# Trainium2 transformer kernel: a new order of the same instructions on four engines, new owners for the shared elementwise steps, new PSUM banks

## The diff under test

No function body changes. What changes are the two tables and the order of the calls on TensorE, ScalarE, GpSimd and VectorE; the order of the DMA issues stays. All of `HOMES` is drawn anew. In `BY`, these steps move:

| step | to VectorE | from VectorE to its usual engine | usual engine |
|---|---|---|---|
| `w_hi`, rounding the attention weights | 1, 4, 9 | 0, 8 | ScalarE |
| `w_lo`, their rest | none | 1, 4 | GpSimd |
| `chunk`, rounding the expert weights | 3 | 0, 4, 7 | ScalarE |
| `piece`, their rest | 3, 11, 20 | 5, 6, 9, 14, 17, 18, 21 | GpSimd |
| `probs` | 4, 17, 31 | 13, 15, 16 | GpSimd |
| `t`, copy of transposed probabilities | 4, 7, 10, 12, 14, 21, 23, 26, 27 | 6, 8, 11, 20, 25, 29, 31 | ScalarE |
| `v`, copy of the values | 3, 7 | none | ScalarE |
| `h_hi`, rounding the hidden activations | 0, 5, 8, 20 | 7 | ScalarE |
| `h_lo`, their rest | 0, 3, 13, 18, 20 | 7, 8, 9, 10, 14, 15, 16 | GpSimd |
| `outer`, second half of an outer product | 0, 2 | none | GpSimd |

The start of the lists, and the part around the linear attention:

```diff
 # TensorE
             transpose_y(0, 0)
             project_qk(0)
+            warm(2)
+            scores(0)
             project_v(0, 0)
             project_v(0, 1)
             project_qk(1)
-            scores(0)
             project_qk(2)
...
+            lin_queries_across(0)
+            lin_state(0, 0, 0)
             gate_map(17)
-            down(12)
-            down(13)
-            lin_cumulate(0)
-            down(14)
+            lin_state(0, 0, 1)
+            lin_state(0, 1, 0)
             down(15)
+            lin_state(0, 1, 1)
             down(16)
             down(17)
+            lin_sum(0, 0)
             transpose_back(2, 1)
-            lin_state(0, 0, 0)
-            lin_queries_across(0)
-            lin_state(0, 0, 1)
-            lin_state(0, 1, 0)
-            lin_state(0, 1, 1)
             lin_cross(0)
...
             lin_cumulate(1)
+            transpose_y(3, 0)
+            route(1, 0)
+            up_a(18)
+            up_b(18)
             lin_state(1, 0, 0)
             lin_state(1, 0, 1)
 # GpSimd
             inverse_stds(0, 0, "y")
+            w_lo(1)
+            w_lo(4)
             w_lo(5)
             w_lo(7)
-            w_lo(8)
 # VectorE
-            w_hi(0)
+            stat_vars(0, 0, "y")
+            make_y(0, 0)
+            w_hi(1)
             w_lo(0)
-            stat_vars(0, 0, "y")
-            w_lo(1)
-            make_y(0, 0)
             yT_lo(0, 0)
+            qk_lo(0)
+            w_hi(3)
             w_lo(2)
-            w_hi(3)
+            maxima(0)
...
+            lin_queries(0)
             lin_outer(0, 0)
+            lin_outer2(0, 0)
+            lin_outer(0, 1)
+            lin_attend(0, 0, 0)
+            prod(17)
+            lin_attend(0, 0, 1)
+            weigh(17)
+            lin_attend(0, 1, 0)
+            h_lo(17)
+            lin_attend(0, 1, 1)
+            lin_fold(0, 1)
             stat_rows(2, 1, "branch")
```

More of the change, by code:

```diff
@@ L135 @@
[L135 to L147, removed]
@@ L753, in _ @@
+            project_qk(6)
             transpose_probs(3)
             transpose_probs(4)
-            project_qk(5)
+            scores(4)
+            mix(0)
+            mix(1)
             transpose_probs(5)
-            project_qk(6)
-            scores(4)
             scores(5)
+            mix(2)
+            project_qk(7)
+            transpose_y(0, 1)
+            project_out(0)
             transpose_probs(6)
-            transpose_y(0, 1)
-            project_qk(7)
-            mix(1)
@@ L764, in _ @@
             transpose_probs(7)
-            scores(6)
-            mix(2)
+            project_out(1)
+            project_qk(8)
             project_v(1, 0)
             transpose_probs(8)
+            scores(6)
             transpose_probs(9)
+            project_v(1, 1)
+            project_out(2)
+            mix(3)
+            mix(4)
             scores(7)
-            project_out(0)
-            project_qk(8)
             transpose_probs(10)
             transpose_probs(11)
-            project_out(1)
@@ L776, in _ @@
-            mix(3)
-            mix(4)
-            project_out(2)
+            transpose_probs(12)
             project_qk(9)
-            transpose_probs(12)
-            scores(8)
-            mix(5)
+            fold_gate()
             project_out(3)
             transpose_probs(13)
+            scores(8)
+            scores(9)
+            mix(5)
+            project_qk(10)
+            transpose_probs(14)
             project_out(4)
-            transpose_probs(14)
-            project_v(1, 1)
+            project_qk(11)
@@ L812, in _ @@
             transpose_probs(21)
+            scores(13)
+            project_out(8)
+            transpose_probs(22)
             project_qk(14)
-            transpose_probs(22)
-            project_v(1, 3)
-            scores(13)
             project_qk(15)
+            project_out(9)
             transpose_probs(23)
             transpose_probs(24)
-            project_out(8)
+            scores(14)
             transpose_y(1, 0)
             mix(10)
-            scores(14)
+            mix(11)
+            route(0, 0)
+            up_a(0)
             transpose_probs(25)
-            up_a(0)
-            route(0, 0)
-            project_out(9)
-            scores(15)
-            mix(11)
-            mix(12)
+            up_b(0)
             project_out(10)
-            project_out(11)
+            up_a(1)
             transpose_probs(26)
             transpose_probs(27)
-            up_a(1)
+            up_b(1)
+            project_out(11)
+            scores(15)
+            mix(12)
+            mix(13)
+            up_a(2)
             transpose_probs(28)
-            up_b(0)
-            up_b(1)
             transpose_probs(29)
-            up_a(2)
             project_out(12)
+            up_b(2)
+            gates_across(0, 0)
+            project_out(13)
             up_a(3)
-            gates_across(0, 0)
-            mix(13)
-            mix(14)
+            up_b(3)
+            up_a(4)
             transpose_probs(30)
-            project_out(13)
-            up_b(2)
             transpose_probs(31)
@@ L851, in _ @@
             gate_map(2)
-            up_b(3)
+            mix(14)
+            mix(15)
+            up_b(4)
             project_out(14)
             gate_map(3)
-            mix(15)
-            up_a(4)
-            up_b(4)
+            gate_map(4)
             project_out(15)
-            gate_map(4)
             up_a(5)
+            down(0)
             transpose_back(1, 1)
             up_a(6)
+            down(1)
+            down(2)
             up_b(5)
-            down(0)
             up_a(7)
+            gate_map(5)
             up_b(6)
-            gate_map(5)
-            down(1)
-            up_a(8)
             gate_map(6)
             up_b(7)
+            up_a(8)
             transpose_y(1, 1)
-            down(2)
             down(3)
-            route(0, 1)
             up_b(8)
             gate_map(7)
+            route(0, 1)
+            down(4)
             up_a(9)
             up_b(9)
+            gate_map(8)
+            down(5)
+            down(6)
+            up_b(10)
             up_a(10)
-            gate_map(8)
-            down(4)
-            down(5)
-            up_b(10)
+            up_a(11)
+            down(7)
             gates_across(0, 1)
-            down(6)
-            up_a(11)
-            gate_map(10)
-            down(7)
-            up_b(11)
-            gate_map(11)
             down(8)
             up_a(12)
+            gate_map(10)
             transpose_back(2, 0)
+            up_b(11)
+            up_b(12)
+            gate_map(11)
             gate_map(12)
-            gate_map(13)
-            up_b(12)
             up_a(13)
@@ L977, in _ @@
             down(18)
+            up_b(26)
+            up_b(27)
+            down_bias(0)
+            gates_across(1, 1)
             down(19)
-            gates_across(1, 1)
             down(20)
@@ L1164, in _ @@
             exps(3)
+            exps(4)
             qk_hi(4)
-            exps(4)
+            exps(5)
             t_copy(1)
-            exps(5)
             t_copy(2)
-            o_hi(0)
             exps(6)
-            t_copy(4)
+            w_hi(8)
+            split_chunk(0)
             qk_hi(5)
             exps(7)
-            w_hi(9)
+            o_hi(0)
+            o_hi(1)
             t_copy(5)
+            exps(8)
             qk_hi(6)
-            exps(8)
             exps(9)
+            yT_hi(0, 1)
+            qk_hi(7)
             exps(10)
-            yT_hi(0, 1)
-            o_hi(1)
-            t_copy(7)
-            qk_hi(7)
+            t_copy(6)
             exps(11)
+            o_hi(2)
+            t_copy(8)
+            qk_hi(8)
+            t_copy(9)
             split_chunk(2)
             exps(12)
+            o_hi(3)
+            o_hi(4)
+            v_copy(1, 1)
             exps(13)
-            o_hi(2)
-            t_copy(9)
-            qk_hi(8)
             exps(14)
+            t_copy(11)
+            qk_hi(9)
+            t_copy(13)
             exps(15)
-            o_hi(3)
-            t_copy(10)
-            o_hi(4)
-            qk_hi(9)
-            t_copy(12)
-            exps(16)
-            o_hi(5)
-            exps(17)
-            t_copy(13)
-            v_copy(1, 1)
-            t_copy(14)
-            qk_hi(10)
-            t_copy(15)
-            split_chunk(3)
-            o_hi(6)
-            exps(18)
             fold_take()
             split_proj()
+            exps(16)
+            exps(17)
+            o_hi(5)
+            qk_hi(10)
+            exps(18)
+            t_copy(15)
+            v_copy(1, 2)
+            exps(19)
+            o_hi(6)
+            qk_hi(11)
+            split_chunk(4)
+            split_small(0)
             o_hi(7)
+            exps(20)
             t_copy(16)
-            exps(19)
-            split_chunk(5)
+            qk_hi(12)
             make_outT(1, 0)
```

(336 more changed lines are left out.)

403 lines of the change are left out of this document (189 added, 214 removed), and 45 rows, old and new, of tables (BY, HOMES).

## The computation

```python
x = x + _layernorm(_L0_attn_ref(_layernorm(x), w_qkv, w_out, b_out))      # softmax attention, 16 heads of 64
x = x + _layernorm(_L0_ffn_ref(_layernorm(x), ...))                       # shared + 8 experts, hidden 256, top 2
x = x + _layernorm(_L1_attn_ref(_layernorm(x), Wq, Wk, Wv, Wo, gw, sw))   # gated linear attention, 16 heads of 8
x = x + _layernorm(_L1_ffn_ref(_layernorm(x), ...))                       # shared + 16 experts, inter 64, top 2

# _L1_attn_ref, the core:
KV = jnp.einsum('blhd,blhe->blhde', K, V)
Gc = (jnp.exp(jnp.clip(jnp.cumsum(jnp.log(g), axis=1), -30.0, 30.0)) + 1e-06)[..., None]
S = jnp.cumsum(KV * R / Gc, axis=1) * Gc
out = jnp.einsum('blhd,blhde->blhe', Q, S).reshape(B, L, D)
return out @ Wo.T
# both _ffn_ref, the core: silu(x @ w1) * (x @ w2), times the gate of the expert, @ w3; all experts are computed
```

## Where the time went without the edit

| | |
|---|---|
| time, median of 3 | 185.96 us (185.62 to 202.48) |
| profiled execution: time, and span of its slowest core | 185.84 us, 184.0 us |
| spans of the 8 cores | 182.9 to 184.0 us |
| TensorE (PE) busy | 167.2 us, 91% |
| TensorE weight loads (PEld) busy | 140.4 us, 76% |
| VectorE (DVE) busy | 162.0 us, 88% |
| ScalarE (ACT) busy | 123.4 us, 67% |
| GpSimd (POOL) busy | 100.7 us, 55% |
| chain that ended last, share of TensorE, VectorE, ScalarE, GpSimd | 65%, 13%, 6%, 5% |

### One profiled run, no edit

How to read it: one execution, slowest core, us unless ns; L and a number is a source line. 1 busy time by engine, 2 the same in 40 slices (tenths; PEclk the granted TensorE clock), 3 DMA queues, 4 the chain that set the end, 5 groups by cost and what they waited for, 6 DMA issues and landing times.

```text
span 184.0 us, 4026 instructions; the slowest of 8 cores (182.9 to 184.0 us)
## 1 busy us (share of the span) xinstructions
PE 167.2 (91%) x1286; PEld 140.4 (76%) x1286; DVE 162.0 (88%) x498; ACT 123.4 (67%) x319; POOL 100.7 (55%) x134
## 2 busy tenths in 40 slices
PE   7789999999999999999999999997876996879880
PEld 6568787778798778888899999995462595868770
DVE  1479989997989999999998999998998889789995
ACT  2177999997999999993743535580140388998630
POOL 1117976865398687959454006504626626635751
PEclk9999999999999999999999999999998799999998
DMA  4895910005631003400000000000000000000001
GB/s 94 142 356 170 265 45 2 4 2 162 187 114 55 4 0 124 138 0 0 4 0 5 0 2 0 4 0 0 0 4 0 2 0 0 4 0 0 4 0 57
DMA packets 4164, 8.96 MB, mean 49 GB/s; under 512 B 432, under 2 KB 2096, under 8 KB 4144
## 3 DMA queue, kind: packets, MB, share of 16 engines
q1 hardware_dynamic: 3568, 8.45, 15.5%
q10 hardware_dynamic: 576, 0.26, 0.5%
HBM read 8.45 MB, written 0.26 MB: 47 GB/s over the span
## 4 chain that ended last, share of the span: by engine, by line
PE 65%; DVE 13%; ACT 6%; POOL 5%; issue 4%; DMA 4%; POOLq 0%; SPq 0%; DVEq 0%; ACTq 0%
PE bank L178 17%; PE bank L173 10%; PE bank L570 8%; PE bank L557 7%; PE bank L539 5%; PE bank L657 5%; DMA raw<-in_w_qkv 4%; PE bank L705 4%; DVE h L1854 2%; PE bank L665 2%; POOL probs L1392 2%; DVE neg_max L1649 1%; ACT silu L1066 1%; ACT b_part L1076 1%; DVE hw_lo L1842 1%
## 5 line engine op out<-in xcount | busy, mean ns | idle before, releaser
L1392 POOL TENSOR_SCALAR probs<-probs,inv_sum 128x256 f32<-128x256 f32 x58 | 29.7, 528 | 11.4 <-DVE inv_sum L1654 11.3
L173 PE MATMUL bank<-yT_hi,up_hi 128*128 128x256 f32 x108 | 31.7, 294 | 1.7 <-ACT silu L1066 1.7
L1028 ACT ACTIVATE probs<-bank,neg_max 128x256 f32<-128x256 f32 x64 | 30.1, 494 | 2.0 <-DVE neg_max L1649 1.8
L178 PE MATMUL bank<-yT_lo,up_hi 128*128 128x256 f32 x108 | 30.3, 280 | 0.0
L178 PE MATMUL bank<-yT_hi,up_lo 128*128 128x256 f32 x108 | 30.1, 279 | 0.0
L173 PEld LDWEIGHTS bank<-yT_hi,up_hi 128*128 128x128 f32 x108 | 20.4, 188 | 2.8 <-ACT silu L1066 1.9
L1649 DVE TENSOR_REDUCE neg_max<-bank 128x2 f32<-128x512 f32 x32 | 21.4, 679 | 1.0 <-PE bank L539 0.9
L178 PEld LDWEIGHTS bank<-yT_hi,up_lo 128*128 128x128 f32 x108 | 20.4, 189 | 0.0
L178 PEld LDWEIGHTS bank<-yT_lo,up_hi 128*128 128x128 f32 x108 | 20.3, 188 | 0.0
L1141 ACT ACTIVATE hw_hi<-h 128x512 fp32r<-128x512 f32 (+1 forms) x24 | 14.6, 614 | 8.1 <-DVE h L1854 6.6
L1366 POOL TENSOR_TENSOR rstd_branch<-var_eps,const 128x2 f32<-128x2 f32 x8 | 6.7, 838 | 23.6 <-DVE var_eps L1550 23.6
(11 more groups left out here) (224 smaller groups left out, 516.3 us busy)
## 6 DMA issues: line engine op xcount, KB each, us to landing
raw<-in_w SPq DMA_DIRECT2D x9, 576.0 KB, 4.0
raw<-in_w_qkv SPq DMA_DIRECT2D x4, 256.0 KB, 8.0
raw<-in_w_out SPq DMA_DIRECT2D x1, 512.0 KB, 7.9
small<-in_small SPq DMA_DIRECT2D x1, 431.0 KB, 8.2
raw<-in_w_qkv SPq DMA_DIRECT2D x2, 192.0 KB, 7.7
const<-in_const SPq DMA_DIRECT2D x1, 269.0 KB, 7.5
x<-in_x SPq DMA_DIRECT2D x2, 128.0 KB, 5.8
out<-x SPq DMA_DIRECT2D x2, 64.0 KB, 1.6
```

The lines of the kernel that those rows point to most:

```text
L173: pe.matmul(out, wh, xh, start=start, stop=False)
L178: ins = pe.matmul(out, lhs, rhs, start=False, stop=(stop and i == 1))
L1028: ins = act.activation(probs[:, u % 4, q * N:(q + 1) * N], at("score", u)[:, q * N:(q + 1) * N], ACT.Exp, bias=neg_max[:, u % 4, q:q + 1], ...
L1392: ins = pool.tensor_scalar(v, v, inv_sum[:, u % 4, q:q + 1], 1.0, ALU.mult, ALU.mult)
```

## Expected

TensorE was taken to bound the kernel, so only its idle time could be recovered: 1.2 + 0.9 + 0.2 + 0.1 = 2.4 us off 185.96, hence 183.6 us, with a range of 180.8 to 186.5 us.

## On the chip

Slower: a run takes 3.4% more time than it did.

The changed kernel takes 192.18 us (median of 10), the kernel before 185.9 us (median of 10). The ratio is 1.034, with a 95% interval of 1.031 to 1.038: slower, where 183.6 us had been forecast. Some executions of either kernel (4 of 10 before, 1 of 10 after) took 202 to 209 us with a lower granted clock on some cores, and the ratios here leave them out. The profiled execution's spans run from 187.2 to 190.1 us over the cores; before they ran from 182.9 to 184.0 us.

What follows compares the result with a forecast made beforehand.

Steps and rivals of the forecast that it cites:

- TensorE bounds the kernel: Whole kernel: TensorE busy 167.2 of 184.0 us, without idle time in the first expert layer, so almost no gain there.
- Two outer products move from GpSimd to VectorE: Linear attention: two of four outer products take 0.68 us on VectorE instead of 1.19 us on GpSimd, made back to back.
- 1.2 of the 3.15 us from 127 to 140 us: Where the streams' linear attention starts: 1.2 us of TensorE's 3.15 us idle time was forecast as recovered.
- 0.9 of the 3.28 us from 153 to 165 us: Where the second router stands in the way: 0.9 us of TensorE's 3.28 us idle time was forecast as recovered.
- The strongest way to the other side: Expert weights and hidden activations released late by GpSimd's splits: four delays of 0.5 us, 188.0 us, at worst near 190.
- Slower by over 2%: Whole kernel: the outcome of a time more than 2% above the kernel before, given a chance of 0.08.
- Head and tail: Head: two weight rests to GpSimd, VectorE sooner at the first maxima, 0.2 us net; tail, the closing layernorms, 0.1 us.

## Afterwards

### Why the prediction was wrong

**The main cause.** The new order brings TensorE's waits together around 132 to 139 us, its granted clock falls from 2.4 to 1.2 GHz, and it stays there until 150 us, and on four of the eight cores again for about 3 us from 163 us on (on two more in part). With small idle matmuls in those two gaps, and nothing else changed, the kernel takes 186.65 instead of 192.18 us, 0.3% over the kernel before (0.15 to 0.5%). Stream 1 still enters its linear attention as late as without them. In the kernel before, 17 such matmuls change nothing (185.98 against 186.29 us). So 5.5 of the 6.3 us are the clock's, and about 0.5 us (0.3 to 0.9) are left for everything else that the change did.

By the Trainium skill, page "TensorE: Matmul & The Clock Gate", section "HAM oscillation — how this bites in real kernels", a wait for a DMA behind each block of matmuls, in its example some 3 to 5 us long, puts the clock back to half rate every time. By that rule, the trace agrees as to the fall (0.52 from 136 to 150 us), but here no single wait is longer than 1.63 us: four of 0.53, 0.47, 1.63 and 0.47 us lie within 5 us. The section "Terms" of the page puts the penalty at about the throttled time times one minus the clock ratio; as an estimate that is (14 + 3) * 0.5 = 8.5 us here, above the 5.5 us measured, and the measurement decides; TensorE was not busy in all of that time (10.52 of 14 us).

**TensorE bounds the kernel, so the attention and the first expert layer can give nothing.** Right as to gains. But this stretch could lose, and on some cores it did. The second layernorm's output of stream 0 is transposed at 118.8 us, before at 118.5, yet with 12 matmuls fewer ahead of it. From 100 to 110 us TensorE is busy for 10.00 of 10.00 us in both kernels, but from 110 to 118 us it is now busy for 6.83 of 8.00 us on cores 0, 4 and 6, where before it was busy for all 8.00. That one wait of 1.17 us is most of the 1.4 us by which idle time grew on the slowest core.

**Two outer products move from GpSimd to VectorE, at 0.68 instead of 1.19 us, and stream 0's linear attention gains by it.** Right as far as it goes: they take 0.68 us there, and that stream's output projection starts 2.4 us sooner. How much of this is the owners' and how much the order's was not separated. (The 128x512 product was called half a bank; it is half of the outer product of one tile.)

**Of TensorE's idle time, 1.2 of the 3.15 us from 127 to 140 us and 0.9 of the 3.28 us from 153 to 165 us were put down as recovered.** This step failed, for two reasons: in place of its gain of 2.1 us the kernel lost 6.3 us in all. First, it followed one stream. VectorE turns to stream 1's statistics only after stream 0's products, at 133.1 instead of 127.4 us, and TensorE keeps that stream's last three expert steps between and behind stream 0's prefix sums: stream 1 enters its linear attention at 137.6 instead of 131.9 us, and the work that had covered its layernorm has been spent. The idle time from 127 to 140 us stayed what it was, 3.23 against 3.15 us. From 153 to 165 us it did fall, to 2.48 us, but that is no proof of the 0.9 us, as other work lies in that window now: the transposition that opens stream 1's second expert layer is at 161.1 instead of 156.4 us, behind a wait of 1.74 us. Second, the step priced idle time at its own length and put the clock at nothing, and the clock cost 5.5 us. The kernel before already had a mean granted clock of 0.87 in the window from 140 to 153 us, which lies between the two that the sum was drawn from.

**The strongest way to the other side was that GpSimd's longer splits release weights and hidden activations late, for 188 to 190 us.** The direction was right, and the mechanism is there once instead of four times: the wait of 1.17 us in the first expert layer is for hidden activations that VectorE makes late behind two of GpSimd's splits. It is not the main cause: with all of those splits in place but the gaps filled the kernel takes 186.65 us. Slower by over 2% had been given a chance of 0.08, which left out that idle time can also grow dearer where it is.

**Head and tail, 0.3 us in all.** Too small to tell from the rest.

**What stays open.** Whether the order between 118 and 156 us could be mended alone was tried by exchanging that stretch between the two kernels, both ways. All three such kernels took 194 to 197 us, through waits at the seams, so they price nothing. The kernel before with only the new stretch, with the owners and banks of its steps, repeats the wait of 1.63 us and has a mean clock of 0.55 over the next 14 us, which shows that this stretch suffices for the fall. That the place of stream 1's expert steps within it is what matters is read from the timelines and was not tried by itself.

### What to carry to other kernels

When a schedule is changed, compare the granted clock window by window before looking for slower instructions: the same sum of idle time can cost little beyond itself when it is spread (3.15 us, and behind it about 3 us at half clock on four of the eight cores, whose removal gained nothing that could be measured) and several microseconds more when it is gathered (3.23 us, clock down to 0.52 for 14 us behind it). A sum that prices TensorE's instructions at one length cannot see this, so an order that it likes should be judged with the largest cluster of TensorE's waits beside its total. A few matmuls without use in such a cluster are a cheap test of whether the clock is what is lost, and a control on the other kernel shows whether they help in some other way (here 0.9985, no difference).

### What the runs showed of the hardware

The same program has different clocks on different cores. In the changed kernel, behind the wait at 159 to 162 us the mean of 163 to 168 us is 0.66 on cores 0, 5, 6 and 7, 0.75 and 0.77 on cores 3 and 4, and 1.00 on cores 1 and 2. The first four span 189.2 to 190.1 us, the last two 187.4 and 187.2 us, and the slowest core sets the time.

GpSimd holds VectorE up in the changed kernel, and on three cores TensorE with it. VectorE's timeline on core 0, GpSimd's beneath it, and TensorE's:

```profile
113.93 0.30 DVE L1546 BATCH_NORM_AGGREGATE mean_var_y<-stats 128x2 f32<-128x6 f32 x2
114.27 1.31 DVE L1550 TENSOR_SCALAR var_eps<-mean_var_y 128x2 f32<-128x2 f32 x1
```

```profile
113.02 2.53 POOL L1405 TENSOR_TENSOR hw_lo<-h,hw_hi 128x512 fp32r<-128x512 f32 x2
```

```profile
116.32 0.35 PE L639 MATMUL bank<-gT,pick 128*128 128x256 f32 x1 [1.17 <-DVE h L1830]
```

The same two-column operation takes 0.17 us at 133.87 us, with GpSimd idle; here it takes 1.31 us and ends with GpSimd's two splits, and the product `h` behind it (at 115.49 us) comes too late for TensorE. It is a matter of the moment: on all eight cores the operation starts 1.24 to 1.25 us behind the start of the first split, about where the second one begins (each takes half of 2.53 us, as an estimate). On cores 0, 4 and 6 it then takes 1.31 us and TensorE waits for 1.17 us, on the other five cores it takes 0.17 us and there is no such wait. The statistics ahead of it run beside the splits and are not held up (0.30 us, as at 133.53 us with GpSimd idle). The Trainium skill, page "SBUF — State Buffer", section "SBUF: two separate sides", says that GpSimd and a VectorE operation of certain kinds (in a two-port mode, or with two inputs in SBUF) lock a shared pair of ports: the one that starts first keeps it for its whole instruction, and the other is fully blocked. The trace agrees, with 1.31 against 0.17 us on some cores and not on others; which mode this operation ran in it does not show.
